# DLRM tower: first table selections by single tables, and one-hot builds with the tables innermost

**Trace summary.** The page is one execution under the profiler, slowest core; times in us unless marked ns, Lnnn a source line. Parts: engine busy times, 40 slices in busy tenths (PEclk is TensorE's granted clock), DMA queues, the critical chain, the costliest instruction groups (busy, mean ns, idle before and its releaser), DMA issues.

```text
span 370.6 us, 13890 instructions
## 1 busy us (share of the span) xinstructions
PE 340.2 (92%) x6144; PEld 307.5 (83%) x6144; DVE 215.1 (58%) x422; ACT 191.9 (52%) x324; POOL 263.3 (71%) x276
## 2 busy tenths in 40 slices
PE   0498899989989999999999999999999999898986
PEld 0398888878879888899989999899998999796766
DVE  2489988745653576456654675466673576425142
ACT  2245556556653555553674645463664555457431
POOL 5777777777777777777877787777877777773330
PEclk9999999999999999999999999999999999999999
DMA  6999945433442433433432433433443323331110
GB/s 194 230 220 246 258 150 161 138 86 72 115 106 71 107 84 95 117 100 73 107 113 71 111 85 95 113 98 81 114 105 87 94 78 96 77 71 37 25 23 1
DMA packets 23927, 39.88 MB, mean 108 GB/s; under 512 B 6602, under 2 KB 14906, under 8 KB 23868
## 3 DMA queue, kind: packets, MB, share of 16 engines
q0 software_dynamic: 8576, 16.89, 18.0%
q1 hardware_dynamic: 11260, 13.20, 15.6%
q10 hardware_dynamic: 4032, 8.91, 7.9%
HBM read 35.87 MB, written 0.01 MB: 97 GB/s over the span
## 4 chain that ended last, share of the span: by engine, by line
PE 80%; DVE 7%; DMA 6%; ACT 3%; issue 2%; SPq 1%; ACTq 0%; DVEq 0%
PE bank_s L449 40%; PE bank_g L480 14%; PE bank_m L499 8%; PE bank_t L464 7%; PE bank_m L542 6%; DMA products<-in_tbl 5%; PE bank_m L488 3%; DVE onehot L694 3%; DVE lo L680 2%; ACT vecs L565 1%; DMA vecs<-products 1%; PE bank_s L542 1%; PE bank_s L499 1%; DVE products L705 1%; PE bank_s L488 1%
## 5 line engine op out<-in xcount | busy, mean ns | idle before, releaser
L422 POOL DMA_INDIRECT gathered<-in_tbl,ids_all x256 | 255.5, 998 | 79.9 <-issue 76.2
L449 PE MATMUL bank_s<-onehot,hi 125*128 125x256 f32 x656 | 175.9, 304 | 18.1 <-DVE lo L680 14.8
L694 DVE TENSOR_SCALAR onehot<-spread,row 125x768 fp32r<-125x768 int32 (+1 forms) x246 | 129.5, 562 | 61.9 <-PE bank_s L449 53.0
L449 PE MATMUL bank_s<-onehot,lo 125*128 125x256 f32 x656 | 164.5, 285 | 0.0
L449 PEld LDWEIGHTS bank_s<-onehot,hi 125*128 125x128 f32 x656 | 126.3, 193 | 25.5 <-issue 11.5
L449 PEld LDWEIGHTS bank_s<-onehot,lo 125*128 125x128 f32 x656 | 126.9, 193 | 0.8 <-issue 0.5
L565 ACT ACTIVATE vecs<-bank_t 128x512 f32<-128x512 f32 x64 | 77.9, 1217 | 47.4 <-PE bank_t L464 33.6
L705 DVE COPY products<-bank_g 26x416 f32<-26x416 f32 x64 | 37.7, 589 | 50.7 <-PE bank_g L480 36.6
L480 PEld LDWEIGHTS bank_g<-vecs 128*26 128x26 f32 x4096 | 45.4, 103 | 21.0 <-issue 18.7
L480 PE MATMUL bank_g<-vecs 128*26 128x26 f32 x4096 | 56.3, 191 | 4.9 <-issue 3.9
L565 ACT ACTIVATE vecs<-bank_s 128x256 f32<-128x256 f32 (+1 forms) x112 | 48.6, 611 | 6.5 <-PE bank_s L449 6.1
(11 more groups left out here) (60 smaller groups left out, 187.5 us busy)
## 6 DMA issues: line engine op xcount, KB each, us to landing
spread<-in_ids_select ACTq DMA_DIRECT2D x20, 384.0 KB
gathered<-in_tbl,ids_all POOLq DMA_INDIRECT x256
products<-in_tbl SPq DMA_DIRECT2D x9, 448.0 KB
dense<-in_dense_t SPq DMA_DIRECT2D x8, 128.0 KB, 3.5
spread<-in_ids_select ACTq DMA_DIRECT2D x7, 128.0 KB
packed<-products SPq DMA_DIRECT2D x14, 64.0 KB
spread<-in_ids_select SPq DMA_DIRECT2D x2, 384.0 KB
products<-in_w_pairs SPq DMA_DIRECT2D x1, 768.0 KB, 5.7
```

The lines of the kernel that those rows point to most:

```text
L422: pool.indirect_dma_start(out=gathered[:, t % 2, SLOT_OF_GROUP[g] + j, :], out_offset=None, in_=tables[f - 1][:, :], in_offset=bass.Indire ...
L449: last = nc.tensor.matmul(dst[:, at:at + COLS], part[0:SEL_P, c * D:(c + 1) * D], onehot[0:SEL_P, number % HOT_SLOTS, j * COLS:(j + 1) * C ...
L694: nc.vector.tensor_scalar(onehot[0:SEL_P, number % HOT_SLOTS, 0:n * COLS].rearrange("p (k b) -> p k b", k=n), ids_of(u, SEL_P), rows[0:SEL ...
```

**Starting point.**

| | before |
|---|---|
| time, median of 3 runs | 369.65 us |
| profiled execution | 372.44 us, span 370.6 us |
| TensorE matmul (PE) busy | 340.2 us, 92% |
| weight load (PEld) busy | 307.5 us, 83% |
| VectorE (DVE) busy | 215.1 us, 58% |
| ScalarE (ACT) busy | 191.9 us, 52% |
| GpSimd (POOL) busy | 263.3 us, 71% |
| chain of waits, largest shares | PE 80%, DVE 7%, DMA 6%, ACT 3% |
| granted TensorE clock | 1.0 |

**Reference program.**

```python
e = [tbl_f[ids[:, f]] for f in range(26)]
all_vecs = concatenate([dense_proj[:, None, :], stack(e, 1)], 1)      # 2048 x 27 x 128
inter = einsum('bnd,bmd->bnm', all_vecs, all_vecs)                    # upper triangle: 351 products
h = concatenate([dense_proj, inter[triu], dense_proj], 1)             # 607 columns
h = relu(h @ W_top1 + b_top1)                                         # 512
h = relu(h @ W_top2 + b_top2)                                         # 256
y = h @ W_top3
```

**Patch.** The first step's three features become three more steps of one feature each (SINGLES), which the first two pairs use in turn: feature by feature, pair 0 and then pair 1. A single build is 125x256, and nine of them fit in the place of three wide ones. Table 0 is loaded and split in two halves. The first ids come in smaller transfers, and the ids of the gathers in two. In every pair the builds of steps 1 and 2 loop over the samples outside and over the three tables inside; layout and values of the one-hot block stay as they are. The list of early steps is renumbered accordingly.

```diff
+SELECTED = [f for fs, _ in STEPS for f in fs]
+SINGLES = [len(STEPS) + j for j in range(len(STEPS[0][0]))]
+STEPS += [([f], STEPS[0][1]) for f in STEPS[0][0]]
+HALF_CHUNKS = STEPS[0][1] // 2
-SELECTIONS = [(0, 0), (1, 0), (0, 1), (1, 1), (0, 2), (0, 3), (1, 2), (1, 3)]
+SELECTIONS = [(i, q) for q in SINGLES for i in (0, 1)]
+NSINGLE = len(SELECTIONS)
+SELECTIONS += [(0, 1), (1, 1), (0, 2), (0, 3), (1, 2), (1, 3)]
...
+NARROW = CHUNKS_BEFORE[NSINGLE]
+THIRDS = HOT_SLOTS * WIDEST
+SAMPLES_FIRST = (1, 2)
...
+def hot_place(number):
+    if number < NARROW:
+        return number % THIRDS // WIDEST, number % WIDEST * COLS
+    return (number + 1) % HOT_SLOTS, 0
+
+def builds_after(number):
+    if number >= NARROW:
+        return [number + HOT_SLOTS]
+    out = [number + THIRDS] if number + THIRDS < NARROW else []
+    return out + [n for n in range(NARROW, NARROW + HOT_SLOTS)
+                  if number == max(m for m in range(NARROW) if hot_place(m)[0] == hot_place(n)[0])]
...
-    out = [("lead",)] + [(part, k) for k in range(3) for part in ("table_hi", "table_lo")]
+    out = [("lead", 0, HALF_CHUNKS), ("table_hi", 0, 0), ("table_lo", 0, 0), ("lead", HALF_CHUNKS, THIRDS),
+           ("table_hi", 0, 1), ("table_lo", 0, 1), ("table_hi", 1, 1)]
...
-            sp.dma_start(ids_all[:, :, :], ids_gather).then_inc(s_ids, 16)
-            load_spread(sp, 0)
-            for k in range(3):
-                load_table(sp, k)
-            load_spread(sp, 1)
-            load_dense(0)
+            sp.dma_start(ids_all[:, 0:2, :], ids_gather[:, 0:2, :]).then_inc(s_ids, 16)
+            load_first_ids(sp, 0)
+            load_table(sp, 0)
+            load_first_ids(sp, 1)
+            load_table(sp, 1)
+            load_single_ids(sp, 0)
+            load_single_ids(sp, 1)
+            load_table(sp, 2)
+            sp.dma_start(ids_all[:, 2:TILES, :], ids_gather[:, 2:TILES, :]).then_inc(s_ids_rest, 16)
...
-                nc.vector.tensor_scalar(
-                    onehot[0:SEL_P, number % HOT_SLOTS, 0:n * COLS].rearrange("p (k b) -> p k b", k=n),
-                    ids_of(u, SEL_P),
-                    rows[0:SEL_P, c:c + 1], None, ALU.is_equal).then_inc(s_onehot, 1)
+                slot, column = hot_place(number)
+                to, ids = onehot[0:SEL_P, slot, column:column + n * COLS].rearrange("p (k b) -> p k b", k=n), ids_of(u, SEL_P)
+                if SELECTIONS[u][1] in SAMPLES_FIRST:
+                    to, ids = to.rearrange("p k b -> p b k"), ids.rearrange("p k b -> p b k")
+                nc.vector.tensor_scalar(to, ids, rows[0:SEL_P, c:c + 1], None, ALU.is_equal).then_inc(s_onehot, 1)
```

More of the change, by code:

```diff
@@ L18 @@
 SEL_P = 125
-NSEL = sum(len(fs) for fs, _ in STEPS)
-STEP_AT = [sum(len(fs) for fs, _ in STEPS[:q]) for q in range(len(STEPS))]
+SELECTED = [f for fs, _ in STEPS for f in fs]
+NSEL = len(SELECTED)
+SINGLES = [len(STEPS) + j for j in range(len(STEPS[0][0]))]
+STEPS += [([f], STEPS[0][1]) for f in STEPS[0][0]]
+STEP_AT = [SELECTED.index(fs[0]) for fs, _ in STEPS]
+HALF_CHUNKS = STEPS[0][1] // 2
 WIDEST = max(len(fs) for fs, _ in STEPS)
@@ L31 @@
 PLACES = SPREAD_SLOTS + 3
-PLACE_OF = [0, 1, 2, 3, 0, 4, 1, 0] + [(u + 1) % SPREAD_SLOTS for u in range(8, len(SELECTIONS))]
-EARLY_IDS = 4
+PLACE_OF = [i for _ in SINGLES for i in (0, 1)] + [2, 3, 0, 4, 1, 0]
+PLACE_OF += [(u + 1) % SPREAD_SLOTS for u in range(len(PLACE_OF), len(SELECTIONS))]
+EARLY_IDS = NSINGLE + 2
 CHUNKS_BEFORE = [sum(STEPS[q][1] for _, q in SELECTIONS[:u]) for u in range(len(SELECTIONS) + 1)]
+NARROW = CHUNKS_BEFORE[NSINGLE]
+THIRDS = HOT_SLOTS * WIDEST
+SAMPLES_FIRST = (1, 2)
 STAGES = 3
@@ L41 @@
 SLOT_OF_GROUP = [sum(len(g) for g in GROUPS[:k]) for k in range(NGROUPS)]
-ORDER = [0] + [f for fs, _ in STEPS for f in fs] + [f for g in GROUPS for f in g]
+ORDER = [0] + SELECTED + [f for g in GROUPS for f in g]
 assert sorted(ORDER) == list(range(VECS))
@@ L100, in use_of_place, with splits_until @@
 def use_of_place(u):
-    return PLACE_OF[:u + 1].count(PLACE_OF[u])
+    return sum(PLACE_OF[v] == PLACE_OF[u] and SELECTIONS[v][1] not in (SINGLES[0], SINGLES[-1]) for v in range(u + 1))
+def splits_until(k, half=1):
+    return 1 + half if k == 0 else k + 2
+def hot_place(number):
[8 more added lines that the diff above has]
+                  if number == max(m for m in range(NARROW) if hot_place(m)[0] == hot_place(n)[0])]
 def chunks_of(i, q):
@@ L109, in chunks_of @@
     more = [("spread", u + 2)] if EARLY_IDS <= u + 2 < len(SELECTIONS) else []
-    at = 1 if u + 2 <= 6 else 6
+    at = 1 if u + 2 <= EARLY_IDS + 2 else 6
     return out[:at] + more + out[at:] + [("evict", u, 0), ("evict", u, 1)]
@@ L160, in plan @@
     last = PAIRS - 1
-    out = [("lead",)] + [(part, k) for k in range(3) for part in ("table_hi", "table_lo")]
-    early = {at: [("table_hi", k)] for at, k in ((4, 3), (8, 4), (12, 5), (16, 6), (20, 7), (24, 8), (29, 9))}
-    early.update({at: [("table_lo", k)] for at, k in ((6, 3), (10, 4), (14, 5), (18, 6), (22, 7), (27, 8), (33, 9))})
-    for at, step in ((20, clump(0, 0)), (24, clump(0, 1)), (28, clump(0, 2)), (31, clump(0, 3))):
+    out = [("lead", 0, HALF_CHUNKS), ("table_hi", 0, 0), ("table_lo", 0, 0), ("lead", HALF_CHUNKS, THIRDS),
+           ("table_hi", 0, 1), ("table_lo", 0, 1), ("table_hi", 1, 1)]
+    early = {at: [("table_hi", k, 1)] for at, k in ((12, 2), (22, 3), (32, 4), (42, 5), (50, 6), (54, 7), (58, 8), (62, 9))}
+    early.update({at: [("table_lo", k, 1)]
+                  for at, k in ((9, 1), (20, 2), (28, 3), (37, 4), (45, 5), (53, 6), (57, 7), (61, 8), (65, 9))})
+    for at, step in ((51, clump(0, 0)), (55, clump(0, 1)), (59, clump(0, 2)), (63, clump(0, 3))):
         early[at] = early.get(at, []) + step
-    out += weave(chunks_of(0, 0) + chunks_of(1, 0) + chunks_of(0, 1) + chunks_of(1, 1) + chunks_of(0, 2) + chunks_of(0, 3),
-                 early) + [("w1",)]
+    singles = [step for u in range(NSINGLE) for step in chunks_of(*SELECTIONS[u])]
+    out += weave(singles + chunks_of(0, 1) + chunks_of(1, 1) + chunks_of(0, 2) + chunks_of(0, 3), early) + [("w1",)]
     out += weave(chunks_of(1, 2) + chunks_of(1, 3), {1: clump(1, 0), 4: clump(1, 1), 7: clump(1, 2), 18: clump(1, 3)})
@@ L277, in dlrm_tower @@
         s_ident0, s_ident, s_iota, s_rows = sem("s_ident0"), sem("s_ident"), sem("s_iota"), sem("s_rows")
-        s_ids, s_small, s_w1d, s_w1p, s_w2 = sem("s_ids"), sem("s_small"), sem("s_w1d"), sem("s_w1p"), sem("s_w2")
+        s_ids, s_ids_rest = sem("s_ids"), sem("s_ids_rest")
+        s_first = [sem(f"s_first{i}") for i in range(2)]
+        s_small, s_w1d, s_w1p, s_w2 = sem("s_small"), sem("s_w1d"), sem("s_w1p"), sem("s_w2")
         s_raw = [sem(f"s_raw{k}") for k in range(NSEL)]
+        s_raw_half = sem("s_raw_half")
         s_hi, s_lo = sem("s_hi"), sem("s_lo")
@@ L314, in load_table, with part_of @@
         def load_table(engine, k):
-            f = [f for fs, _ in STEPS for f in fs][k]
             _, _, raw, chunks = table_of(k)
-            src = tables[f - 1].rearrange("(p c) d -> p (c d)", c=chunks)
+            src = tables[SELECTED[k] - 1].rearrange("(p c) d -> p (c d)", c=chunks)
             lead = SEL_P // 16 * 16
+            if k == 0:
+                half = HALF_CHUNKS * D
+                engine.dma_start(raw[0:lead, 0:half], src[0:lead, 0:half]).then_inc(s_raw_half, 16)
+                engine.dma_start(raw[lead:SEL_P, 0:half], src[lead:SEL_P, 0:half]).then_inc(s_raw_half, 16)
+                engine.dma_start(raw[0:lead, half:], src[0:lead, half:]).then_inc(s_raw[0], 16)
+                engine.dma_start(raw[lead:SEL_P, half:], src[lead:SEL_P, half:]).then_inc(s_raw[0], 16)
+                return
             if STAGES <= k < 9:
-                engine.wait_ge(s_lo, k - STAGES + 1)
+                engine.wait_ge(s_lo, splits_until(k - STAGES))
             engine.dma_start(raw[0:lead, :], src[0:lead, :]).then_inc(s_raw[k], 16)
             engine.dma_start(raw[lead:SEL_P, :], src[lead:SEL_P, :]).then_inc(s_raw[k], 16)
+        def part_of(k, half):
+            if k > 0:
+                return slice(0, table_of(k)[3] * D)
+            return slice(half * HALF_CHUNKS * D, (half + 1) * HALF_CHUNKS * D)
         def products(t):
@@ L340, in ids_of @@
             if place < SPREAD_SLOTS:
-                ids = spread[0:partitions, place, 0:n * COLS]
+                at = STEP_AT[SELECTIONS[u][1]] * COLS if u < NSINGLE else 0
+                ids = spread[0:partitions, place, at:at + n * COLS]
             elif place == SPREAD_SLOTS + 1:
@@ L356, in load_spread, with load_first_ids, load_single_ids @@
                 .then_inc(s_spread[PLACE_OF[u]], 16)
+        def load_first_ids(engine, i):
+            engine.dma_start(spread[:, i, 0:COLS], ids_select[i:i + 1, 0, :].to_broadcast([P, COLS])) \
+                .then_inc(s_first[i], 16)
+        def load_single_ids(engine, i):
+            n = len(SINGLES)
```

(71 more changed lines are left out.)

**Estimate beforehand.** The prediction took VectorE, making one-hot columns and split tables, to bound the kernel until about 56.19 us, and TensorE later. It summed 369.65 + 3.5 (front) + 2 (later builds) to 375 us, between 364 and 385.

**Outcome.** Slower: a run takes 20.0% more time than it did.

The changed kernel takes 445.6 us (six runs, 440.96 to 447.84) against 369.92 us before: 76 us slower. The ratio, 1.200 (95% interval 1.196 to 1.204), counts fast runs alone and so leaves out the slowest of the six, 447.84 us, which is also the profiled one.

What follows compares the result with a forecast made beforehand.

Steps and rivals of the forecast that it cites:

- the earlier start: Start of the kernel: TensorE begins some 4 us earlier, VectorE reaches the second step about as before, at 29.66 us.
- about 850 ns: Builds with tables innermost: taken as 850 ns each, between bounds of the present 641 ns and about 930 ns.
- 120, 24 and 96: Builds counted as written with tables innermost: 24 in the front, 96 later as 16 in each of six pairs.
- 3.5 us: Front: 24 builds at 0.21 us more each make 5 us, less about 1.5 us, so 3.5 us slower.
- 20 us of which a tenth counts: Later pairs: 96 builds add 20 us to VectorE, idle 42% of the span; about 2 us should reach TensorE.
- the fast case: Whole kernel: builds cost as now, earlier start remains, gathers hold nothing up: 367 us; chance 0.31 for faster by over 0.5%.
- The direction, slower: Whole kernel: slower by over 0.5%, given a chance of 0.52.
- the sum: Whole kernel: 369.65 us before, plus 3.5 in the front and 2 from later builds, or 375 us.

**Why the prediction was wrong.**

The main cause of the 76 us is that runs of one-hot builds with the tables innermost hold up GpSimd's gathers. In such a build no element is a neighbour of the one written before it, and the steps, mostly of 256 columns, are called hops here. A gather takes 1321 ns on average in place of 998, 256 of them 82.7 us more; nearly all of it lies in 33 gathers of over 2.05 us, where before the longest took 2.01. The last gather ends 81.7 us later, and the chain of the changed kernel lies 73% in gathers and 17% in the gaps between their issues. With the loop order put back and all the rest of the change kept, the kernel took 369.64 us, 0.999 of before; with the loop order alone in the old kernel it took 448.77 us.

1. *VectorE makes the start slow; 48 single builds cost 7.1 us more than 16 wide ones, and the earlier start gives that back.* The earlier start came, and gave back more than forecast. TensorE began at 7.25 us in place of 11.12, the 4 us that were forecast, but VectorE came to the second step at 26.56 us, where 29.66 us, about as before, was forecast. With the loop order put back it came to the last step of the start at 53.43 us, 2.8 us before the old kernel. That gain did not show in the time: 369.64 against 370.39 us, a ratio of 0.999 with an interval of 0.996 to 1.002.
2. *A build with hops costs about 850 ns instead of 641.* Near the mark: builds in a row follow each other every 0.82 to 0.90 us (four in 3.26 us, six in 5.37 us) where in-order ones do every 0.64 us. The single records overlap and are longer. The 160 wide builds of the spread buffers average 905 ns; if the 48 of them in the old order kept 636 ns, their mean with all orders put back, the other 112 took about (160 x 905 - 48 x 636) / 112 = 1020 ns. Over the kernel VectorE was busy for 255.1 us, against 219.7 with the loop order put back: 35.4 us more for 128 such builds, 0.28 us each where 0.21 was forecast. The forecast counted only 120, 24 and 96, and left out the eight of the last step of the start. The Trainium skill (Vector Engine (DVE) Microarchitecture Reference, Measured stream behaviour on trn2) gives 1.71 ns a column in place of 1.05 where the destination hops on every element, and by this ratio 641 ns become about 1.0 us, an estimate. The single records agree with it, 1020 ns, and the pace of a row of builds is faster.
3. *In the start this makes 3.5 us.* It made none: VectorE came to the last step at 56.28 us against 56.19. The hops cost 2.9 us there, 53.43 against 56.28 us, where 5 were forecast, and the gain of the single tables, 2.8 us, paid for them.
4. *The later builds reach TensorE only through VectorE's own time, 20 us of which a tenth counts.* This step failed, and with it the time, 375 us and at most 385. The forecast asked only who waits for VectorE's results, and not who else is slowed while VectorE works. After the change TensorE waited 54.5 us for gathers. The gathers appeared only as a condition of the fast case, where they "trail TensorE by only some microseconds" and "hold nothing up"; they ran ahead of TensorE, and no price was put on their delay. The page before already showed how exposed they are: 255.5 us busy and 76.2 us of issue gaps, 331.7 us in a stream that ended at 336.88 us. GpSimd waited for almost nothing, and the last transposes of its data came at 344.5 us. So at most some 7 us of delay could be hidden, an estimate from these two times, and the 82 us that came could not.

The direction, slower, was right by luck: it was forecast from the start and VectorE's longer builds, to which the sum gave 5.5 us, while TensorE's waits for one-hot builds, 4.7 us after the change and 1.7 with the loop order put back, are a few of the 76 us at most. TensorE's granted clock of 0.931 goes with it: TensorE now waits 54.5 us for gathers, and from 70 to 80 us, after 10 us in which it was busy for 5.48, it was granted 0.66, a mean of the full and the half level. The time is not set there, as TensorE has only 6% of the chain.

Two rivals for the holding fell. It is not the length of one instruction: with each build cut in two halves of about 0.62 us the gathers still took 1293 ns and the kernel 442.36 us. A VectorE without pauses is not enough either: in the old kernel VectorE was busy for all of the 10 us from 30 to 40, and GpSimd, 7.56 us busy, ran gathers of 0.94 us. What remains open is why in-order builds let gathers through, the longest in 2.01 us, and hopping ones do not, and whether the hops of the reads or those of the writes matter; these were not taken apart. Builds made by a comparison with two tensor inputs also held gathers without hops, to 1159 ns on average (the kernel took 407.03 us), and to 1295 ns with them (442.84 us); why they do is open too.

**What to carry to other kernels.**

Before changing an operation on one engine, look for a stream on another that has no idle time of its own, even where it is not on the chain: here 256 gathers that waited for almost nothing, at most some 7 us ahead of their use. The order in which VectorE walks a tile is part of that question, as the same values in the same layout cost 76 us more when written with the innermost step across tables. Where GpSimd issues gathers, compare their mean and their longest duration in the first trace of any change to a VectorE loop.

**What the runs showed of the hardware.**

A gather issued by GpSimd keeps it busy for 0.94 us when undisturbed, and once for 18.34 us while VectorE made hopping builds and split tables without a pause; of the 33 gathers of over 2.05 us 32 ended 0.10 to 0.13 us after the end of a build. In the old kernel, from 30 to 40 us, in-order builds and splits of tables back to back left gathers at 0.94 us; over that whole kernel the mean was 998 ns and the longest 2.01 us. Two-input comparisons in order (951 ns each) raised the mean over the kernel from 1008 to 1159 ns. The hops also cost VectorE itself: a two-input comparison takes 1527 ns with hops instead of 951, and a one-input build follows the one before it every 0.82 to 0.90 us instead of every 0.64.
